# One-hots by pairs of edges, four bins' lanes in one operation, and source indices loaded by groups in a graph network's first layer

**Profiler page.** One profiled execution on the slowest core, in us unless ns is written; L12 is line 12 of the kernel. 1 busy time (PEld: TensorE's weight loads), 2 busy tenths in 40 slices (PEclk: granted clock), 3 DMA queues, 4 the chain that ended last, 5 costly groups with the idle time before them and its releaser, 6 DMA issues.

```text
span 4635.6 us, 78354 instructions
## 1 busy us (share of the span) xinstructions
PE 4306.1 (93%) x29751; PEld 2105.9 (45%) x29752; DVE 2624.9 (57%) x6899; ACT 1324.1 (29%) x2063; POOL 2811.6 (61%) x2740
## 2 busy tenths in 40 slices
PE   1489998898899999999999999999999999999998
PEld 0234444343444434555554554554555555555554
DVE  5699998899899941222223455454344443454545
ACT  1666666666666630000101111111011110000001
POOL 0375665556655505777764776763777774776674
PEclk7699999999999999999999999999999999999999
DMA  5355555555555567666677666668677778666664
GB/s 59 104 166 176 180 177 180 169 177 172 174 178 180 177 201 212 202 198 199 192 204 225 194 192 188 191 193 218 202 204 208 205 209 237 196 188 192 189 192 131
DMA packets 943556, 861.49 MB, mean 186 GB/s; under 512 B 235004, under 2 KB 887336, under 8 KB 943081
## 3 DMA queue, kind: packets, MB, share of 16 engines
q1 hardware_dynamic: 828552, 727.56, 52.0%
q0 software_dynamic: 74880, 115.33, 9.9%
q10 hardware_dynamic: 39746, 13.52, 1.6%
HBM read 715.92 MB, written 140.26 MB: 185 GB/s over the span
## 4 chain that ended last, share of the span: by engine, by line
PE 74%; DVE 18%; issue 2%; DVEq 1%; ACT 1%; POOL 1%; DMA 1%; SPq 1%; ACTq 0%; POOLq 0%
PE dense_sum L1589 18%; PE pair L1589 16%; PE dense_sum L1620 13%; PE pair L1620 9%; DVE work L1320 5%; PE pair L1581 4%; DVE work L1318 4%; DVE onehot L1129 4%; PE window L1429 2%; PE conv L1517 2%; PE window L1435 1%; PE side L1502 1%; PE conv L1520 1%; PE pair L1435 1%; PE pair L1517 1%
## 5 line engine op out<-in xcount | busy, mean ns | idle before, releaser
L1589 PE MATMUL dense_sum<-counts,parts 128*128 128x448 fp8e4 x5880 | 1355.0, 353 | 8.3 <-DMA counts<-matrix 5.6
L625 POOL DMA_INDIRECT row_parts<-table_a,index_all x928 | 966.2, 1041 | 520.9 <-issue 290.6
L625 POOL DMA_INDIRECT row_parts<-table_b,index_all x928 | 964.5, 1039 | 498.0 <-issue 372.5
L845 ACT CAST counts<-pair 128x784 fp8e4<-128x784 f32 x1120 | 894.9, 813 | 452.5 <-PE pair L1581 424.7
L1581 PE MATMUL pair<-work 128*128 128x392 bf16 x2240 | 708.8, 339 | 124.1 <-DVE work L1320 92.3
L1589 PEld LDWEIGHTS dense_sum<-counts,parts 128*128 128x128 bf16 x5880 | 553.5, 98 | 528.0 <-issue 98.4
L1589 PE MATMUL pair<-counts,parts 128*128 128x448 fp8e4 x3920 | 789.9, 353 | 0.0
L1620 PE MATMUL dense_sum<-counts,parts 128*64 128x448 fp8e4 x5880 | 739.3, 362 | 0.0
L1320 DVE TENSOR_SCALAR work<-iota_x,work 128x392 bf16<-128x392 f16 x2240 | 726.0, 324 | 0.0
L673 POOL DMA_INDIRECT row_parts<-table_x,index_all x464 | 609.0, 1312 | 127.0 <-issue 117.5
L1318 DVE TENSOR_SCALAR work<-count,work 128x128 bf16<-128x128 bf16 x2240 | 588.3, 263 | 104.6 <-PE pair L1581 100.8
(11 more groups left out here) (206 smaller groups left out, 2844.6 us busy)
## 6 DMA issues: line engine op xcount, KB each, us to landing
counts<-matrix SPq DMA_DIRECT2D x700, 784.0 KB
matrix<-counts SPq DMA_DIRECT2D x140, 784.0 KB, 3.8
row_parts<-table_a,index_all POOLq DMA_INDIRECT x928
row_parts<-table_b,index_all POOLq DMA_INDIRECT x928
edge_in<-in_edge_attr_dram SPq DMA_DIRECT2D x195, 64.0 KB
table_a<-turned_parts SPq DMA_DIRECT2D x56, 168.0 KB
table_b<-turned_parts SPq DMA_DIRECT2D x56, 168.0 KB
row_parts<-table_x,index_all POOLq DMA_INDIRECT x464
```

Source lines behind the costliest of these rows:

```text
L625: pool.indirect_dma_start(out=row_parts[:, k, j, :], out_offset=None, in_=tables[layer], in_offset=bass.IndirectOffsetOnAxis(ap=of_tile(j) ...
L845: act.copy(to[:, :, :, i, :], pair_bank[number % 2][:, :, 0:COLUMNS].rearrange("p i (b c) -> p i b c", c=SPAN), saturate=False).then_inc(S ...
L1589: pe.matmul(dense_of(layer, batch), parts[:, c * CHUNK + i, 0:2 * D], counts_of(slot, i), start=first, stop=False)
```

**Starting point.**

| | before |
|---|---|
| median of 3 runs | 4655.27 us (4640.96 to 4663.43) |
| profiled execution: its time, span | 4637.31 us, 4635.6 us |
| busy over the span: TensorE, VectorE, ScalarE, GpSimd | 93%, 57%, 29%, 61% |

**Task.**

```python
def conv(h, W, b):                       # three of these, ReLU between
    m = jnp.concatenate([h[dst], h[src], edge_attr], axis=1) @ W + b
    return jax.ops.segment_sum(m, dst, num_segments=n_nodes)
x = _layernorm(x + L0(x), axis=-1)
def _gcn_conv(x, W, b, src, dst, norm, n_nodes):   # two of these, ReLU between
    msgs = (x @ W)[src] * norm[:, None]
    return jax.ops.segment_sum(msgs, dst, num_segments=n_nodes) + b
x = _layernorm(x + L1(x), axis=-1)
```

**Modification.** In layer 0 the one-hots of units are laid out with pairs of edges innermost. The lanes of four bins are compared in one operation, into a ring of their own, and TensorE reads every second element of these one-hots. The source indices of a loose group are loaded three groups ahead into three buffers, in every layer; the buffer for all of them is gone. The constant rows are made in another order.

```diff
-        index_all = sb("index_all", [P, LOOSE, TILES], I32)
+        index_held = sb("index_held", [P, INDEXES, TILES], I32)      # INDEXES = 3
-        count_16 = sb("count_16", [P, WINDOW], BF16)
+        count_two = sb("count_two", [P, WINDOW, 2], BF16)
+        count_16 = iota_x[:, 0:WINDOW]
+        onehot_two = onehot[:, :, :, :].rearrange("p k j w -> p k (j w)")
+        onehot_two = onehot_two.rearrange("p k (h w j) -> p k h w j", w=WINDOW, j=2)
+        lane_ring = build[:, 0:lane_words].bitcast(BF16).rearrange(
+            "p (r h w j) -> p r h w j", r=LANE_RING, h=LANE_BINS // 2, j=2)   # LANE_RING = 3, LANE_BINS = 4
+        ring = build[:, lane_words:lane_words + ring_words].bitcast(BF16).rearrange("p (r c) -> p r c", r=RING)
...
+            def index_load(number):
+                i = number % LOOSE
+                slot = number % INDEXES
+                held = TAIL if i == LOOSE - 1 else P
+                of = src[edges + i * GROUP:edges + i * GROUP + held * TILES]
+                if number >= INDEXES:
+                    gathered = number - INDEXES
+                    sp.wait_ge(landed[gathered % 2], (gathered // 2 + 1) * TILES * 16)
+                sp.dma_start(index_held[0:held, slot, :], of.rearrange("(p j) -> p j", j=TILES)).then_inc(index_in[slot], 16)
...
+                        if q - 1 in plan.group_of:
+                            number = layer * LOOSE + plan.group_of[q - 1] + INDEXES
+                            if number < LAYERS * LOOSE:
+                                index_load(number)
...
+                        pool.wait_ge(index_in[number % INDEXES], 16 * (number // INDEXES + 1))
-                        gather(layer, i % 2, lambda j: index_all[:, i, j:j + 1])
+                        gather(layer, i % 2, lambda j: index_held[:, number % INDEXES, j:j + 1])
...
+                def hot_lanes(t, i):
+                    d, v = divmod(t, CHUNKS)
+                    b = v * PER_WINDOW + LANE_BINS * i
+                    number = t * PER_WINDOW // LANE_BINS + i
+                    slot = number % LANE_RING
+                    reach(dve, S["bin_done"], (number - LANE_RING + 1) * LANE_BINS)
+                    lanes = lane_h[d % 2][:, b:b + LANE_BINS].rearrange("p (h o j) -> p h o j", o=1, j=2)
+                    dve.tensor_tensor(lane_ring[:, slot, :, :, :],
+                                      count_two[:, :, :].unsqueeze(1).to_broadcast((P, LANE_BINS // 2, P, 2)),
+                                      lanes.to_broadcast((P, LANE_BINS // 2, P, 2)), ALU.is_equal).then_inc(S["lane_hot"], 1)
...
-                    dve.tensor_scalar(ring[:, slot, 0:P], count_16[:, :], lane_f[d % 2][:, b:b + 1], None,
-                                      ALU.is_equal).then_inc(S["bin_hot"], 1)
-                    dve.tensor_scalar(ring[:, slot, P:P + COLUMNS], iota_x[:, :], x_f[d % 2][:, b:b + 1], None,
+                    dve.tensor_scalar(ring[:, slot, :], iota_x[:, :], x_f[d % 2][:, b:b + 1], None,
                                       ALU.is_equal).then_inc(S["bin_hot"], 1)
...
                     if t < BUILT:
-                        for j in range(4):
-                            hot_bin(t, 4 * i + j)
+                        hot_lanes(t, i)
+                        for j in range(LANE_BINS):
+                            hot_bin(t, LANE_BINS * i + j)
                 def unit(u):
-                    hot_group(S["summed"], u, UNITS[u][1], u % 2)
+                    reach(dve, S["summed"], u - 1)
+                    near_two = of_group(near, UNITS[u][1]).rearrange("p (h o j) -> p h o j", o=1, j=2)
+                    dve.tensor_tensor(onehot_two[:, u % 2, :, :, :],
+                                      count_two[:, :, :].unsqueeze(1).to_broadcast((P, TILES // 2, WINDOW, 2)),
+                                      near_two.to_broadcast((P, TILES // 2, WINDOW, 2)),
+                                      ALU.is_equal).then_inc(S["onehot_ready"], 1)
...
-                    pe.wait_ge(S["bin_hot"], 2 * number + 2)
-                    pe.matmul(pair_bank[pair % 2][:, number % 2, 0:COLUMNS], ring[:, slot, 0:P],
-                              ring[:, slot, P:P + COLUMNS], start=True, stop=True).then_inc(S["bin_done"], 1)
+                    lane = number % LANE_BINS
+                    pe.wait_ge(S["lane_hot"], number // LANE_BINS + 1)
+                    pe.wait_ge(S["bin_hot"], number + 1)
+                    pe.matmul(pair_bank[pair % 2][:, number % 2, 0:COLUMNS],
+                              lane_ring[:, number // LANE_BINS % LANE_RING, lane // 2, :, lane % 2],
+                              ring[:, slot, :], start=True, stop=True).then_inc(S["bin_done"], 1)
...
+                def onehot_of(k):
+                    return [onehot_two[:, k, j // 2, :, j % 2] for j in range(TILES)]
...
-                        edge_sums(window[0], u % 2, onehot[:, u % 2, :, :], 2 * WINDOW).then_inc(S["summed"], 1)
+                        edge_sums(window[0], u % 2, onehot_of(u % 2), 2 * WINDOW).then_inc(S["summed"], 1)
```

More of the change, by code:

```diff
@@ L51, in bass_gnn_resnorm @@
     SLOTS = 4
+    INDEXES = 3
     HALF = BATCHES // 2
@@ L72, in bass_gnn_resnorm @@
     RING = 6
+    LANE_BINS = 4
+    LANE_RING = 3
     BUILT = DENSE * CHUNKS
@@ L216, in bass_gnn_resnorm @@
         build = work[:, 0:3, :, :].rearrange("p n k c -> p (n k c)")
[L217 to L225, removed]
+        lane_words = LANE_RING * LANE_BINS * P // 2
+        ring_words = RING * COLUMNS // 2
+        lane_ring = build[:, 0:lane_words].bitcast(BF16).rearrange(
+            "p (r h w j) -> p r h w j", r=LANE_RING, h=LANE_BINS // 2, j=2)
+        ring = build[:, lane_words:lane_words + ring_words].bitcast(BF16).rearrange("p (r c) -> p r c", r=RING)
+        at = lane_words + ring_words
+        outside, lane_and_x, x_f0, x_f1 = (build[:, at + n * BINS:at + (n + 1) * BINS] for n in range(4))
+        key_i = bin_i = outside.bitcast(I32)
+        x_i = lane_i = lane_and_x.bitcast(I32)
+        x_f = (x_f0, x_f1)
+        at += 4 * BINS
+        lane_h = [build[:, at + n * BINS // 2:at + (n + 1) * BINS // 2].bitcast(BF16) for n in range(2)]
+        at += BINS
+        key_tile = build[0:BINS, at:at + P]
+        assert at + P <= 6 * BATCH
         def of_words(whole, at, rows, columns):
@@ L298, in bass_gnn_resnorm @@
                  "part_high part_rest part_mid rows_ready row_done rstd_ready sums_done passages uneven_ready "
-                 "floor zeroed tail_stored keyed keys_out keys_stored line_done index_in "
+                 "floor zeroed tail_stored keyed keys_out keys_stored line_done "
                  "hist_hot hist_summed hist_held prefix_ready cuts_ready cuts_out cuts_in "
-                 "key_landed key_turned decode_step decoded bin_hot bin_done evicted").split()
+                 "key_landed key_turned decode_step decoded lane_hot bin_hot bin_done evicted").split()
         S = {n: sem(n) for n in names}
@@ L307, in bass_gnn_resnorm @@
         counts_landed = [sem(f"counts_landed{k}") for k in range(SLOTS)]
+        index_in = [sem(f"index_in{k}") for k in range(INDEXES)]
         parts_landed = [sem(f"parts_landed{c}") for c in range(CHUNKS)]
@@ L411, in _ @@
             edges = SCATTERED * GROUP
-            sp.wait_ge(S["cleared"], 7)
+            sp.wait_ge(S["cleared"], 6)
             sp.dma_start(by_group[0:pairs - 1, :],
@@ L428, in _ @@
                          dst[full:E].rearrange("(p j) -> p j", j=TILES)).then_inc(S["dst_in"], 16)
[L429 to L432, removed]
+            def index_load(number):
[7 more added lines that the diff above has]
+                sp.dma_start(index_held[0:held, slot, :], of.rearrange("(p j) -> p j", j=TILES)).then_inc(index_in[slot], 16)
+            for number in range(INDEXES):
+                index_load(number)
             sp.wait_ge(S["prep"], 7)
@@ L614, in _ @@
         def _(pool):
-            pool.iota(count_i[:, 0:P], pattern=[[1, P]], base=0, channel_multiplier=0).then_inc(S["const_i"], 1)
+            pool.iota(count_i[:, 0:COLUMNS], pattern=[[1, COLUMNS]], base=0, channel_multiplier=0).then_inc(S["const_i"], 1)
             pool.wait_ge(S["const"], 2)
@@ L619, in _ @@
             pool.iota(count_i[0:WIDE, 0:P], pattern=[[0, P]], base=0, channel_multiplier=1).then_inc(S["const_i"], 1)
-            pool.wait_ge(S["const"], 6)
-            pool.iota(count_i[:, 0:COLUMNS], pattern=[[1, COLUMNS]], base=0, channel_multiplier=0).then_inc(S["const_i"], 1)
             def gather(layer, k, of_tile):
@@ L648, in _ @@
             pool.wait_ge(S["cuts_in"], 16)
-            pool.wait_ge(S["index_in"], 32)
             is_uneven = pool.value_load(uneven[0:1, 0:1], min_val=0, max_val=1)
@@ L672, in gather_tile @@
                         pool.wait_ge(S["summed"], LOOSE_UNIT_AT[first_plan.group_at[i - 2]] + 1)
+                    if j == 0:
+                        pool.wait_ge(index_in[i % INDEXES], 16 * (i // INDEXES + 1))
```

(40 more changed lines are left out.)

**Forecast.** VectorE was taken to bound layer 0 before and TensorE after: a position falls from 10.6 to 9.3 us, 1.3 us less over 140 positions, 180 us, giving 4,475 us, range 4,385 to 4,620.

**After the run.** The edit saved 3.4% of the run time.

The changed kernel takes 4497.3 us (median of 4 runs, 4489.01 to 4502.41) beside 4653.1 us of the kernel before in the same comparison: a ratio of 0.966, 95% interval 0.964 to 0.969. The forecast was 4,475 us, in a range of 4,385 to 4,620. The profiled execution took 4497.8 us, its span is 4495.9 us.

A forecast was written before the change was run, and what follows sets the result against it.

The forecast's parts named there:

- VectorE set the pace before: While layer 0 builds the count matrix, VectorE, busy 9.9 of 10.6 us a position, sets the pace, TensorE close behind.
- VectorE would be left with 7.8 us a position: In layer 0, faster lane and unit tests free 2.1 us of VectorE's time a position, leaving 7.8 us.
- TensorE would set the pace after: In layer 0 after the change, TensorE, at 8.6 us a position against VectorE's 7.8, sets the pace.
- TensorE's floor of 8.6 us, and 9.3 us with mutual waits: Layer 0 position: chunk matmuls 4.2, bins 2.8, edge sums 0.6, groups and phase steps 1 us; waits make it 9.3.
- The index loads would hide: Index loads, coming three groups ahead, should hide behind other work; layers 1 to 4 keep their time.
- The way to slower: In layer 0 the test keeps its old rate and every-second-element matmuls slow: 0.4 us a position, 4,710 us; slower 0.09.

**Why the prediction was right, and where its sum was off.**

**The main cause.** The kernel became 156 us faster because VectorE's comparisons of two 16-bit operands run at twice the rate once pairs lie innermost in every operand. With everything else of the change kept and only the operands in their old order (one value repeated element by element, the counter innermost), the kernel took 4710 us in place of 4497, which is slower than the 4649 us of the kernel before. With the units' tests in the old order in both, the order of the lane operation alone made the difference between 4710 and 4572 us. The durations give the rate: in the old order 512 elements took 681 ns and 1,024 took 1,212, 1.04 ns for each further element; in the new order 256, 512 and 1,024 elements took 299, 422 and 676 ns, 0.48 to 0.50 ns each. The Trainium skill ("Vector Engine (DVE) Microarchitecture Reference", 5.1) gives two results a cycle to 16-bit operations of two sources if every operand's innermost step is one; the runs agree with it on both sides, 0.50 ns beside 1.04.

**VectorE set the pace before: right, but not alone.** It was busy for 912 of 1,000 us in layer 0, TensorE for 906, while a position (16 bins and their share of the rest) took 10.9 us. Putting only the units' one-hots, or only the lanes, in the new form gave 4573 and 4572 us: each part half of the gain. With the lanes alone VectorE had 8.7 us of work in a position of 10.3, and TensorE was 94% busy. A sum that lets the time follow the fuller of two engines put this variant at 4,510 to 4,545 us. Here each engine waits for the other with neither full, and half of TensorE's idle time is spent waiting for VectorE's test of 392 columns; why it waits there, and what holds this variant at 10.3 us, isn't settled. The kernel with both tests in the old order doesn't fit such a sum either: VectorE had 9.7 us of work in a position of 11.2, less than the 9.9 us of the kernel before.

**VectorE would be left with 7.8 us a position: right.** It was 8.0 us. The lane test holds up the next instruction for 0.34 us where 0.30 was taken, and the unit's test lasts 0.68 us where 0.60 was. The sum also took 1.3 units a position; 163 units beside 1,827 bins are 1.4.

**TensorE would set the pace after: right.** It is busy for 983 of 1,000 us. Cutting half of the lane test, which left VectorE 7.6 us, moved the ratio by 0.003 only, within its uncertainty.

**TensorE's floor of 8.6 us, and 9.3 us with mutual waits: the term that was mis-sized.** The position takes 9.9 us, of which TensorE is busy for 9.7. The sum added the matmuls by their columns. But half of a position alternates matmuls over 64 columns of weights with single bins over 128, and each bin placed between them costs 0.2 us more than its parts: 0.58 us for a bin and two matmuls that need 0.38. Four such places a position make 0.8 us, most of the 1.3 us between the floor and the measured position; what the rest is wasn't tried. In the other half, where all matmuls have 128 columns of weights, a single bin costs nothing more. Placing the bins two by two, in two places, took 4448 us, a ratio of 0.956 beside 0.966. The page before gave a warning: TensorE was busy for 182.59 us in the 200 us of 302 bins, 9.7 us a position, 1.1 us above the floor of the sum.

**The index loads would hide: wrong by a little.** Put alone into the kernel before, they made it 0.13% slower (0.05% to 0.22%, 2 to 10 us). TensorE waited for gathered rows four times behind layer 0's last bin, 10.1 us in all, where the kernel before had one wait of 2.5 us. Why the rows are late then wasn't tried.

**The way to slower: neither half of it came.** It needed two things for its 4,710 us. The first was that the test keeps its old rate in the new order; it doesn't. The second was that matmuls slow down when they read every second element: they don't. The bin's matmul has a mean of 333 ns with such weights and 335 ns with whole ones, and the edge sums that read such a one-hot 220 ns beside 222. That the kernel with the old order took 4710 us is a coincidence: its matmuls read whole one-hots.

The sum forecast 1.3 us a position and 180 us in all. Measured, in one execution of each kernel, are 152 us up to the last bin, 1.08 us a position, and a tail longer by 12 us; the index loads cost 2 to 10 us by the medians. That the forecast came within 22 us of the result owes something to luck: a position took 9.9 us and not 9.3, but the 10.6 us before, from a stretch of 200 us, was also too low, since over 1,000 us it is 10.9.

**What to carry to other kernels.**

Before merging small VectorE operations into a large one, see at which rate the large one will run: with four tests of one operand merged into one of two operands, the kernel took 4710 us at 1.04 ns an element and 4572 us at 0.5 (4649 and 4655 us before), and the rate hung on the innermost step of the broadcast operand. When one engine is relieved, cost the next one's floor in the order in which its work really runs, from a stretch of the trace with that order, not by adding columns, and hold the floor against the time for which that engine is busy already. And a kernel can lose by waits between engines of which none is full: here two parts of a change gave half each, though by a sum of busy times one of them alone should have given most.

**What the runs showed of the hardware that was not expected.**

GpSimd can be held up over many VectorE instructions and not only one. A split of 128 elements took about 0.40 us at its shortest; with both tests in the old order the longest took 6.39 us beside some twenty VectorE instructions, of which the longest was 1.21 us, and in the kernel before the longest took 6.65 us. Both ended 0.26 us after VectorE's next pause began. After the change the longest in the middle of layer 0 was 2.39 us. A busy VectorE is not enough for such a wait, though: in the kernel before (300 to 1,300 us) 88 of the 94 splits shorter than 0.45 us ran beside a VectorE without a pause, and with only the units in the new order a split of 5.71 us ended without one. What decides when GpSimd gets through isn't shown. The Trainium skill ("SBUF — State Buffer", "Who interferes with whom") calls VectorE's second port pair one that it shares with GpSimd, an exclusive lock held for a whole instruction; the traces fit that in that GpSimd can be held up, and the waits are longer than any one instruction.

A single bin over 128 columns of weights between matmuls over 64 cost TensorE 0.2 us more than its parts, and grouping the bins two by two gave back 46 us; reading every second 16-bit element as weights (333 ns a bin beside 335) or as the moving operand (220 ns beside 222) cost nothing that shows.
